# VectorE's orders around z_lo, closing parts behind each group, and expert loads issued ahead of the announcement in front

**Trace summary.** One profiled execution on the slowest core, in us unless ns is written; L12 is line 12 of the kernel. 1 busy time (PEld: TensorE's weight loads), 2 busy tenths in 40 slices (PEclk: granted clock), 3 DMA queues, 4 the chain that ended last, 5 costly groups with the idle time before them and its releaser, 6 DMA issues.

```text
span 293.6 us, 6041 instructions
## 1 busy us (share of the span) xinstructions
PE 275.6 (94%) x1422; PEld 221.5 (75%) x1423; DVE 158.9 (54%) x322; ACT 145.0 (49%) x298; POOL 110.0 (37%) x94
## 2 busy tenths in 40 slices
PE   6999999999999999999999999899999999999950
PEld 2977887777677788888888888678888788787730
DVE  0893653988996777536435534853647433232310
ACT  2716624323486777537446636844847343433320
POOL 0000000002217254753745554465464555554430
PEclk9999999999999999999999999999999999999996
DMA  7995111005998999999995896596566666657252
GB/s 231 410 368 214 71 38 72 37 2 71 259 384 260 281 295 230 275 289 284 232 287 114 162 279 115 110 301 123 89 130 91 129 109 117 105 109 113 38 71 36
DMA packets 17494, 50.88 MB, mean 173 GB/s; under 512 B 3536, under 2 KB 3536, under 8 KB 17424
## 3 DMA queue, kind: packets, MB, share of 16 engines
q0 software_dynamic: 9744, 22.61, 41.4%
q1 hardware_dynamic: 7136, 25.81, 24.1%
q10 hardware_dynamic: 576, 2.10, 1.9%
HBM read 35.75 MB, written 16.85 MB: 179 GB/s over the span
## 4 chain that ended last, share of the span: by engine, by line
PE 75%; DVE 10%; ACT 4%; issue 3%; DMA 3%; DVEq 1%; POOLq 1%; SPq 0%; ACTq 0%
PE bank L929 22%; PE bank L931 21%; PE bank L930 21%; PE bank L1017 5%; DMA wcond<-cond_w 3%; PE bank L994 3%; DVE w_lo L642 2%; PE bank L955 1%; DVE z_lo L793 1%; ACT w_hi L431 1%; POOLq L93 1%; DVE acond L789 0%; DVE wc_lo L604 0%; ACT L454 0%; ACT o_sb L468 0%
## 5 line engine op out<-in xcount | busy, mean ns | idle before, releaser
L1202 POOL DMA_INDIRECT out_rows<-o_sb,row_i x34 | 55.0, 1618 | 37.6 <-issue 24.6
L929 PE MATMUL bank<-w_hi,x_hi 128*128 (+1 forms) x152 | 63.2, 416 | 0.3 <-issue 0.3
L931 PE MATMUL bank<-w_hi,x_lo 128*128 (+1 forms) x152 | 59.5, 391 | 0.0
L930 PE MATMUL bank<-w_lo,x_hi 128*128 (+1 forms) x152 | 59.4, 391 | 0.0
L1185 POOL DMA_INDIRECT xg<-y_rows,row_i x39 | 40.7, 1044 | 45.1 <-DVE acond L808 36.4
L642 DVE TENSOR_TENSOR w_lo<-raw,w_hi (+1 forms) x72 | 45.5, 685 | 9.7 <-ACT w_hi L431 9.1
L454 ACT ACTIVATE bcond<-bank 128x256 f32<-128x256 f32 x46 | 17.7, 384 | 53.0 <-PE bank L931 53.0
L468 ACT COPY o_sb<-bank 128x512 f32<-128x512 f32 x46 | 26.8, 583 | 33.6 <-PE bank L931 33.6
L793 DVE TENSOR_TENSOR z_lo<-bank,z_hi 128x256 fp32r<-128x256 f32 x46 | 19.3, 421 | 40.5 <-ACT z_hi L458 38.9
L431 ACT CAST w_hi<-raw (+1 forms) x72 | 39.6, 619 | 2.9 <-issue 2.5
L929 PE MATMUL bank<-w_hi,z_hi 128*128 (+1 forms) x92 | 37.3, 405 | 3.8 <-DVE z_lo L793 3.8
(11 more groups left out here) (158 smaller groups left out, 378.6 us busy)
## 6 DMA issues: line engine op xcount, KB each, us to landing
raw<-weights SPq DMA_DIRECT2D x24, 768.0 KB, 7.2
y_rows<-y_sb SPq DMA_DIRECT2D x8, 256.0 KB, 2.0
out_rows<-o_sb POOLq DMA_DIRECT2D x8, 256.0 KB, 7.5
xT<-x_t ACTq DMA_DIRECT2D x3, 512.0 KB, 8.0
xg<-y_rows,row_i POOLq DMA_INDIRECT x39, 4.2
out_rows<-o_sb,row_i POOLq DMA_INDIRECT x34, 5.0
xT<-x_t SPq DMA_DIRECT2D x1, 512.0 KB, 7.4
wcond<-cond_w SPq DMA_DIRECT2D x1, 512.0 KB, 9.5
```

The lines of the kernel that those rows point to most:

```text
L929: mm(acc, hi(c), wh(c), start=(c == 0), stop=False)
L930: mm(acc, hi(c), wl(c), start=False, stop=False)
L931: last = mm(acc, lo(c), wh(c), start=False, stop=(c == of - 1))
L1202: pool.indirect_dma_start(out=out, out_offset=bass.IndirectOffsetOnAxis(ap=row_i[:, b:b + 1], axis=0), in_=o_sb[:, b % OUTS], in_offset=No ...
```

**Timings so far.**

| what | value |
|---|---|
| median time, three runs | 295.54 us (294.94 to 296.44) |
| profiled execution: time | 295.37 us |
| profiled execution: span of the core | 293.6 us |
| TensorE busy | 275.6 us (94%) |
| VectorE busy | 158.9 us (54%) |
| ScalarE busy | 145.0 us (49%) |
| GpSimd busy | 110.0 us (37%) |

**Computes.**

```python
# x: 8 x 128 x 512 (1024 tokens), f32
def cond(x, lang):                       # 8 low-rank experts, top 2, added to a dense base
    base = x @ W.T
    logits = x @ Wr.T + one_hot(lang, 8) * 5.0
    gates = softmax over the top 2 of logits
    h = einsum('btd,erd->bter', x, A)
    return base + 2.0 * einsum('bter,bte,eor->bto', h, gates, B)

def ffn(y):                              # 16 experts, top 4, and a shared one
    scores = sigmoid(y @ gate_w.T) + bias
    cw = the top 4 of scores, divided by their sum, at their experts' places
    z = silu(y @ Wg[e].T) * (y @ Wu[e].T)          # 256 wide, for every e
    out = sum over e of (z * cw[:, e]) @ Wd[e].T
    return out + (silu(y @ Sg.T) * (y @ Su.T)) @ Sd.T

out = x + ffn(cond(x, itok_B_0_7))
```

**Patch.** On VectorE, weigh moves from ahead of z_lo to behind it, one of the two blocks_of_slots moves behind the product, one w_lo piece of the first expert moves from tile 5 to tile 6, and three reads of the tables into registers move from ahead of the first block's step to the last shared tile. On ScalarE, VectorE and GpSimd the half group and the closing parts are written once behind each group (with constant indices, under a condition that this group was the last) instead of once at the end with indices from registers. On SyncE each load from the sixth on is issued before the load in front of it is awaited and announced.

```diff
@@ SyncE
             load(RAWS + 1, 1)
-            for n in range(RAWS, TOPK + 1):
-                announce(n % RAWS, n // RAWS)
+            announce(0, 1)
             def later(n, place, turn):
-                with sp.If(n < entries):
-                    sp.wait_ge(w_split, n - (RAWS - 1))
-                    sp.sem_inc(sp_tick, 1)
-                    load(n, place)
-                    announce(place, turn)
+                with sp.If(n < entries + 1):
+                    with sp.If(n < entries):
+                        sp.wait_ge(w_split, n - (RAWS - 1))
+                        sp.sem_inc(sp_tick, 1)
+                        load(n, place)
+                    announce((place - 1) % RAWS, turn - (place == 0))
@@ ScalarE
+            def close(g):
+                if g < GROUPS:
+                    with act.If(half > 0):
+                        block_steps(g * UNROLL + HEAD, g + SHARED_TURNS, HALF_GROUP)
+                        finish(g * UNROLL + (HEAD + HALF_GROUP - 1), HALF_GROUP - 1, g + (SHARED_TURNS + 1))
+                with act.If(half < 1):
+                    finish(g * UNROLL + (HEAD - 1), UNROLL - 1, g + SHARED_TURNS)
             def groups_from(g):
+                if g > 0:
+                    with act.If(groups < g + 1):
+                        close(g)
                 if g < GROUPS:
                     with act.If(groups > g):
                         block_steps(g * UNROLL + HEAD, g + SHARED_TURNS, UNROLL)
                         groups_from(g + 1)
             groups_from(0)
-            with act.If(half < 1):
-                finish(groups * UNROLL + (HEAD - 1), UNROLL - 1, groups + SHARED_TURNS)
-            with act.If(half > 0):
-                block_steps(groups.with_bounds(max_val=GROUPS - 1) * UNROLL + HEAD, groups + SHARED_TURNS, HALF_GROUP)
-                finish(groups * UNROLL + (HEAD + HALF_GROUP - 1), HALF_GROUP - 1, groups + (SHARED_TURNS + 1))
@@ VectorE
-                       4: [lambda: blocks_of_slots(0), lambda: blocks_of_slots(1)],
+                       4: [weigh, lambda: blocks_of_slots(0)],
-                             2: [count_entries, tabulate], 3: [assign_slots, part_slots, weigh],
-                             4: [lambda: lanes(0, 0, CHOICES // 4)],
+                             2: [count_entries, tabulate], 3: [assign_slots, part_slots],
+                             4: [lambda: blocks_of_slots(1), lambda: lanes(0, 0, CHOICES // 4)],
                 if t == TILES - 1:
+                    of_step = None, None, dve.value_load(expert_at(0), min_val=0, max_val=E - 1)
+                    groups = dve.value_load(group_count[0:1, 0:1], min_val=1, max_val=GROUPS)
+                    half = dve.value_load(half_count[0:1, 0:1], min_val=0, max_val=1)
                     low_x(0, 0)
                 if t == TILES - 3:
                     fixed(1, 0, HALF)
                     decode()
-                    fixed(1, HALF, THIRD)
                 if t == TILES - 2:
-                    fixed(1, THIRD, PIECES)
+                    fixed(1, HALF, PIECES)
                     fixed(2, 0, 2 * THIRD - PIECES)
-            of_step = None, None, dve.value_load(expert_at(0), min_val=0, max_val=E - 1)
-            groups = dve.value_load(group_count[0:1, 0:1], min_val=1, max_val=GROUPS)
-            half = dve.value_load(half_count[0:1, 0:1], min_val=0, max_val=1)
             groups_from: a close(g) behind each group, as on ScalarE; the closing part at the end goes
@@ GpSimd
-            column_of_last(b, buf): copies a column of row_i into add_col; add_last_rows(b, buf, nth): scatters with it
+            def close(g):
+                end = HEAD + g * UNROLL
+                for b in range(end - 2, end):
+                    add_rows(b)
+                if g < GROUPS:
+                    with pool.If(half > 0):
+                        for b in range(end, end + HALF_GROUP):
+                            add_rows(b)
             groups_from: a close(g) behind each group, as on ScalarE; the closing part at the end goes
```

More of the change, by code:

```diff
@@ L202, in build @@
         row_i = sb("row_i", [P, COLS], I32)
-        add_col = [sb(f"add_col{i}", [P, 1], I32) for i in range(4)]
         pipe = nc.sbuf_base + (-nc.sbuf_base) % 32
@@ L294, in build @@
         rows_landed = [sem(f"rows_landed{i}") for i in range(OUTS)]
-        add_col_ready = sem("add_col_ready")
         pool_tick = sem("pool_tick")
@@ L366, in _ @@
             load(RAWS + 1, 1)
-            for n in range(RAWS, TOPK + 1):
-                announce(n % RAWS, n // RAWS)
+            announce(0, 1)
             def later(n, place, turn):
-                with sp.If(n < entries):
-                    sp.wait_ge(w_split, n - (RAWS - 1))
-                    sp.sem_inc(sp_tick, 1)
-                    load(n, place)
-                    announce(place, turn)
-            FIRST, LAST = -(-(TOPK + 1) // RAWS), ENTRIES // RAWS
+                with sp.If(n < entries + 1):
[4 more added lines that the diff above has]
+                    announce((place - 1) % RAWS, turn - (place == 0))
+            FIRST, LAST = -(-(TOPK + 1) // RAWS), (ENTRIES + 1) // RAWS
             for n in range(TOPK + 1, FIRST * RAWS):
@@ L382, in _ @@
                     later(turn * RAWS + place, place, turn)
-            for n in range(LAST * RAWS, ENTRIES):
+            for n in range(LAST * RAWS, ENTRIES + 1):
                 later(n, n % RAWS, n // RAWS)
@@ L822, in _, with split_at, expert_at @@
             after_z = {1: [order_choices], 3: [count_groups, rows_of_tables],
-                       4: [lambda: blocks_of_slots(0), lambda: blocks_of_slots(1)],
+                       4: [weigh, lambda: blocks_of_slots(0)],
                        5: [lambda: lanes(0, CHOICES // 4, CHOICES // 2), lambda: lanes(1, 0, CHOICES // 4)]}
             after_product = {0: [lambda: rank_experts(TILES // 2 - 1), choose], 1: [assign_blocks],
-                             2: [count_entries, tabulate], 3: [assign_slots, part_slots, weigh],
-                             4: [lambda: lanes(0, 0, CHOICES // 4)],
+                             2: [count_entries, tabulate], 3: [assign_slots, part_slots],
+                             4: [lambda: blocks_of_slots(1), lambda: lanes(0, 0, CHOICES // 4)],
                              5: [lambda: lanes(1, CHOICES // 4, CHOICES // 2)]}
+            def split_at(b):
+                return table[0:1, SPLIT, bass.ds(b, 1)]
+            def expert_at(b):
+                return table[0:1, EXPERT, bass.ds(b, 1)]
             for t in range(TILES):
@@ L847, in _ @@
                     fixed(2, 2 * THIRD - PIECES, PIECES)
[L849 to L853, removed]
             def step(b, u, begun, beginning, expert, carry=False):
@@ L887, in block_steps @@
                     of_step = step(first + u, u, *of_step, carry=(u == blocks - 1))
+            def close(g):
+                if g < GROUPS:
+                    with dve.If(half > 0):
+                        block_steps(g * UNROLL + HEAD, HALF_GROUP)
+                        low_z(g * UNROLL + (TILES + HEAD + HALF_GROUP - 1), (HEAD - 1) % 2)
+                with dve.If(half < 1):
+                    low_z(g * UNROLL + (TILES + HEAD - 1), (HEAD - 1) % 2)
             def groups_from(g):
+                if g > 0:
+                    with dve.If(groups < g + 1):
+                        close(g)
                 if g < GROUPS:
@@ L895, in _ @@
             groups_from(0)
-            with dve.If(half > 0):
-                block_steps(groups.with_bounds(max_val=GROUPS - 1) * UNROLL + HEAD, HALF_GROUP)
-            low_z(groups * UNROLL + half * HALF_GROUP + (TILES + HEAD - 1), (HEAD - 1) % 2)
         @block.tensor
@@ L1203, in add_rows @@
                                         in_=o_sb[:, b % OUTS], in_offset=None, compute_op=ALU.add).then_inc(rows_landed[b % OUTS], 16)
[L1205 to L1216, removed]
             pool.wait_ge(tables_ready, 1)
@@ L1230, in _, with close @@
                 add_rows(b - 2)
+            def close(g):
+                end = HEAD + g * UNROLL
+                for b in range(end - 2, end):
+                    add_rows(b)
+                if g < GROUPS:
+                    with pool.If(half > 0):
+                        for b in range(end, end + HALF_GROUP):
+                            add_rows(b)
             def groups_from(g):
+                if g > 0:
+                    with pool.If(groups < g + 1):
+                        close(g)
                 if g < GROUPS:
@@ L1240, in _ @@
             groups_from(0)
[L1242 to L1251, removed]
 def lay_out(x, W, Wr, A, B, gate_w, bias, Wg, Wu, Wd, Sg, Su, Sd, lang):
```

**Forecast.** TensorE was taken to bound the kernel, busy from 101 to 264 us almost without a gap. Gains of 0.56 + 0.61 + 0.37 = 1.5 us, less some loss, gave 294.1 us, range 292.4 to 296.2.

**Effect.** Slower: a run takes 1.6% more time than it did.

The changed kernel takes 300.0 us (median of four runs, 298.81 to 302.99) against 295.39 us for the kernel before (median of four runs as well): ratio 1.0162, 95% interval 1.0114 to 1.021. It became slower by 4.6 us. The profiled execution took 298.81 us, with a span of 297.0 us instead of 293.6.

The account below looks back on a forecast made before the run.

Parts of the forecast that it names:

- The loads "should bring almost nothing": SyncE's earlier expert loads: almost no gain, since TensorE waits for no split weights and no load sits on the path.
- Moving weigh on VectorE behind z_lo: Removes TensorE's 0.64 us wait at 76.34 us; counted as nothing, since TensorE waits at the inversion's lanes instead.
- Moving the w_lo piece: Lets VectorE's z_lo start before 87.17 us, saving TensorE's 0.56 us wait; part may be lost at the first gathered rows.
- Moving the three table reads out of the first block's way: Removes 1.14 us in front of VectorE's z_lo at 98.02 us, and with it TensorE's 0.61 us wait.
- The end of the unrolled groups: ScalarE stands 2.30 us before z_hi there; closing parts in line should remove that and TensorE's 0.37 us loss.
- time won ahead of the long busy stretch: TensorE is busy from 101 to 264 us; a microsecond won before or behind that should reach the end nearly whole.
- GpSimd "adds little" at the end: The last scatter stays bound to the last o_sb, so GpSimd's change adds little; no size given.
- The named way to the other side: Six jumps over closing parts each stop ScalarE up to 2.30 us; TensorE loses about 0.7 us each, about 298.5 us.

**Why the prediction was wrong.**

The forecast was 294.1 us, a gain of 1.5 us; the changed kernel took 300.0 us against 295.4 before. Two costs that the forecast did not have are the main cause: the new order of the expert loads, and a shift of TensorE's operands by 128 bytes. With the old order of the loads put back, the changed kernel took 296.29 us (3.7 less); with the 128 bytes put back, 297.26 us (2.7 less); with both, 294.85 us, 0.6 us ahead of the kernel before (ratio 0.9975, interval 0.9956 to 0.9994).

**The loads "should bring almost nothing", since TensorE waits for no split weights. This step failed.** It asked only whether earlier loads help, not what an earlier load takes from the others. Put alone into the kernel before, the new order made it 3.1 us slower (298.55 us; ratio 1.0126, interval 1.0064 to 1.0187). The wait for one load to land before the next was issued had been the pacing: SyncE waited 68.1 us for landings before and 20.5 after. From 96 to 118 us, where the DMA engines were busy nearly all the time already (44.9% of it with SyncE's loads, 54.1% with GpSimd's queue), the loads now moved 5.55 MB instead of 3.43. Gathers issued there landed in 8.8 us instead of 7.3, and the last shared tile's transfer into the output in 8.5 instead of 4.2. TensorE stood 1.24 us at 111 us for rows that landed late. GpSimd, which issues gathers and its transfers into the output in one order, stood behind the late transfer and issued the gather after it 3.5 us later (113.12 us instead of 109.63); TensorE stood 1.26 us for its rows at 123 us. The Trainium skill, page "DMA: Bandwidth & Descriptors", section "Issuing engines are not separate DMA queues", says that DMAs started by different engines run on the same 16 DMA engines and interleave there; the longer landings of GpSimd's transfers beside SyncE's loads (8.5 us instead of 4.2) agree with it.

**Moving weigh on VectorE behind z_lo was counted as nothing, since TensorE would wait for the inversion's lanes instead. This was right.** TensorE's 0.64 us wait at 76 us went, and it waited 0.34 us for the lanes at 83.79 us; the turn of the first block's rows started no earlier (92.14 us before, 92.42 in the changed kernel, 92.21 with loads and addresses put back).

**Moving the w_lo piece, worth 0.56 us in the sum, was mis-sized: it brought nothing.** The wait went, and TensorE then stood 1.12 us for the first gathered rows at 92.42 us. The forecast named this as a possible loss; it took all of it. The gathers start when the inversion's result is decoded, which hardly moved (86.55 us instead of 86.93), and the first of them landed no earlier (92.37 us instead of 92.10).

**Moving the three table reads out of the first block's way, 0.61 us, was right in kind and a little small.** The step in which they stood took 4.84 us instead of 5.68, and 4.77 with loads and addresses put back.

**The end of the unrolled groups, with the closing parts in line, 0.37 us, was too small.** ScalarE's 2.30 us stop there went, as forecast, and with loads and addresses put back the last two steps won 1.0 us.

**That time won ahead of the long busy stretch "should reach the end nearly whole" failed.** With both costs removed TensorE was 0.84 us ahead at the third block and 0.34 us behind four blocks later: it reached an expert whose load landed at 113.73 us, 1.1 us later than before, and stood 0.90 us at 117.86. Here a load did sit on the path.

**That GpSimd "adds little" at the end failed as well, in a small term.** With both costs removed ScalarE's last output piece, which the last scatter takes, was ready 0.16 us later than before (one profiled execution of each), so the reordering had won nothing up to there. The scatter was issued 0.27 us behind it instead of 0.80, and this 0.5 us is about as much as the whole gain of 0.6 us that is left.

**The named way to the other side, each earlier group stopping for 0.7 us as it jumps over a closing part, is not what happened in the changed kernel.** From the eleventh block on none of its steps is longer than the same step before by more than 0.1 us. (With 38 blocks there are seven such jumps, not the six that were counted.) With loads and addresses put back there was one such stop, of VectorE, which cost 0.7 us; that a jump made it is not shown. That the price named for this way, 298.5 us, lies near the result is chance.

**What to carry to other kernels.**

A wait that nobody on the critical path waits for can still be the throttle of a shared resource: before a transfer is started earlier, look at the DMA share of that stretch and at who else lands there (one transfer of GpSimd went from 4.2 to 8.5 us). When a diff removes or adds a tensor, compare the addresses of all that follow, and read the distance of TensorE's matmuls in both traces: 5 ns on each of 684 products (38 blocks of 18; one more is turned and not computed) made a shift that cost 2.5 us, more than the rest of the change won. Undo such side effects one by one, since together they hid a gain of 0.6 us.

**What the runs showed of the hardware.**

The distance of consecutive f32r matmuls of 512 columns depends on where their operands start: 227.4 to 227.9 ns when stationary operand and weights both start 128 bytes above a multiple of 256, 232.3 to 232.5 ns when the stationary one starts on the multiple, from 140 to 186 us in the eight kernels measured, at a granted clock of 1.00. In the first stage, with the streamed weights on the multiple and the stationary operand 128 above one, it is 232.1 ns instead of 229.6 (kernel before with the addresses alone shifted). The turns of xg, whose operands the shift moved too, took 272 or 273 ns in all of them.

With the new order of the loads TensorE itself stopped for short times that no wait explains: 0.16 us at 136.73 us with the new loads alone, 0.20 us at 137.15 us in the changed kernel, 0.43 and 0.25 us at 134.39 and 136.29 us in the changed kernel with the 128 bytes put back, and none there with the old order. What it waited for the traces do not show; the kernel before has such a stop too, elsewhere (0.32 us at 269.82 us).
